# A two-layer bf16 matmul chain on eight cores: the second layer by seven block products in place of eight, with its results and half of the next input staged through device memory

**Trace summary.** How to read it: one execution, slowest core, us unless ns; L and a number is a source line. 1 busy time by engine, 2 the same in 40 slices (tenths; PEclk the granted TensorE clock), 3 DMA queues, 4 the chain that set the end, 5 groups by cost and what they waited for, 6 DMA issues and landing times.

```text
span 2091.4 us, 25126 instructions; the slowest of 8 cores (2080.4 to 2091.4 us)
## 1 busy us (share of the span) xinstructions
PE 1986.1 (95%) x9260; PEld 913.2 (44%) x9260; DVE 925.4 (44%) x1170; ACT 367.4 (18%) x536; POOL 169.3 (8%) x324
## 2 busy tenths in 40 slices
PE   3899999999999999999999999999999999999992
PEld 3433444444444444444443344444444444444452
DVE  5138865444432222222217965544443444444453
ACT  3222322111110000000032333111110000000022
POOL 3000000010001111111000000100010000000000
PEclk9799999999999999999999999999999999999996
DMA  9142445455576666666433345455559777777729
GB/s 176 32 96 111 81 81 90 82 87 95 91 139 126 124 133 131 125 132 131 96 56 134 68 81 91 81 90 92 90 102 189 147 141 157 146 142 156 150 72 287
DMA packets 84973, 242.16 MB, mean 116 GB/s; under 512 B 9451, under 2 KB 9709, under 8 KB 84721
## 3 DMA queue, kind: packets, MB, share of 16 engines
q0 software_dynamic: 46080, 151.02, 45.5%
q1 hardware_dynamic: 38614, 88.50, 12.6%
q10 hardware_dynamic: 160, 1.05, 0.2%
HBM read 332.16 MB, written 59.36 MB: 187 GB/s over the span
## 4 chain that ended last, share of the span: by engine, by line
PE 87%; DVE 6%; DMA 3%; issue 2%; ACT 1%; DVEq 0%; SPq 0%; ACTq 0%; POOLq 0%
PE ps L701 42%; PE ps L628 33%; PE ps L694 1%; DMA OUT<-B 1%; DVE A L972 1%; DMA W<-U 1%; DVE B L972 1%; PE ps L586 1%; DVE Cr L977 1%; PE ps L596 1%; PE ps L618 1%; PE ps L548 1%; PE ps L543 1%; PE ps L549 1%; DVE W L981 1%
## 5 line engine op out<-in xcount | busy, mean ns | idle before, releaser
L701 PE MATMUL ps<-B,W 128*128 128x512 bf16 x2048 | 452.6, 379 | 1.4 <-DMA W<-U 1.4
L701 PE MATMUL ps<-A,W 128*128 128x512 bf16 x2048 | 452.6, 379 | 0.3 <-DMA W<-U 0.3
L628 PE MATMUL ps<-Cr,W 128*128 128x512 bf16 x1536 | 348.1, 379 | 1.9 <-DVE Cr L977 1.3
L701 PEld LDWEIGHTS ps<-B,W 128*128 128x128 bf16 x2048 | 200.3, 98 | 243.2 <-issue 1.8
L701 PEld LDWEIGHTS ps<-A,W 128*128 128x128 bf16 x2048 | 200.3, 98 | 242.2 <-issue 0.8
L628 PE MATMUL ps<-B,W 128*128 128x512 bf16 x1024 | 230.6, 381 | 3.5 <-DVE cc L1029 2.1
L628 PE MATMUL ps<-A,W 128*128 128x512 bf16 x1024 | 228.9, 379 | 3.1 <-DVE cc L1029 1.7
L628 PEld LDWEIGHTS ps<-Cr,W 128*128 128x128 bf16 x1536 | 149.8, 98 | 184.7 <-issue 5.1
L981 DVE TENSOR_TENSOR W<-W 128x2048 bf16<-128x2048 bf16 x160 | 195.4, 1222 | 8.8 <-DMA W<-V 2.0
L1140 DVE TENSOR_TENSOR B<-ps,Cr 128x512 bf16<-128x512 f32 x64 | 44.2, 691 | 334.3 <-PE ps L701 334.3
L1140 DVE TENSOR_TENSOR A<-ps,Cr 128x512 bf16<-128x512 f32 x64 | 44.2, 691 | 257.7 <-PE ps L701 257.7
(11 more groups left out here) (319 smaller groups left out, 1453.1 us busy)
## 6 DMA issues: line engine op xcount, KB each, us to landing
W<-V POOLq DMA_DIRECT2D x128, 512.0 KB, 7.4
W<-U POOLq DMA_DIRECT2D x128, 512.0 KB, 7.3
Cr<-XD SPq DMA_DIRECT2D x64, 256.0 KB, 6.4
OUT<-B SPq DMA_DIRECT2D x32, 512.0 KB, 18.0
A<-u POOLq DMA_DIRECT2D x32, 256.0 KB, 27.1
XD<-A SPq DMA_DIRECT2D x32, 256.0 KB, 2.0
YD<-B SPq DMA_DIRECT2D x32, 256.0 KB, 7.7
B<-u POOLq DMA_DIRECT2D x32, 256.0 KB, 7.7
```

Source lines behind the costliest of these rows:

```text
L628: m = t.matmul(b, W[:, slot * 2048 + i * 128:slot * 2048 + i * 128 + 128], mov[:, 512 * i:512 * i + 512], start=(first and i == 0), stop=( ...
L701: m = t.matmul(o, W[:, w0:w0 + 128], cht(u, 16 * h + i, tb), start=(h == 0 and i == 0), stop=(h == 1 and i == 15), skip_group_check=True)
```

**Starting point.**

- time, median of 3 runs: 2094.12 us (2093.48 to 2378.67)
- profiled execution: 2092.93 us, span 2091.4 us on its slowest core
- spans of the eight cores: 2080.4 to 2091.4 us
- mean granted TensorE clock: 0.979 to 0.984
- TensorE busy: 1986.1 us, 95% of the span
- VectorE busy: 925.4 us, 44%
- ScalarE busy: 367.4 us, 18%
- chain that ended last: TensorE 87%, VectorE 6%, DMA 3%
- of it, second layer (L701) and first layer (L628): 42% and 33%

**Task.**

```python
x = layernorm(x + s4_convolution(x))          # x: (8 sequences, 2048 rows, 4096), fp32
W_eff = U * S @ Vh  +  (U4 * S4 * relu(D)) @ R @ Vh4      # (4096, 4096), the second term of rank 4
x = layernorm(x + x @ W_eff.T + bias)
# S4 kernel K: from the state matrices, by a Cauchy sum and an inverse FFT
# s4_convolution: causal convolution of each row with K along its 4096 elements, plus D * x
```

**Patch.** The second layer gets the block scheme of the first: 16 pairs of output chunks, each by seven products of 16 matmuls and four low-rank matmuls. VectorE makes five weight sums for each pair, sums of input blocks between the layers, and combines the products and the kept input in ten additions of 128 x 512. The results no longer stay in the large region: they are written to four staging tiles and stored to YD (half 0) or YD1 (24 of the 32 chunks of half 1), and these 24 are read back into region Cr at the end, before the turn. The first 16 chunks of the next u are loaded during the second layer of half 0, the other 16 after it. The tiles that hold the kept input, the sums and the squares move out of Cr into the region of the other half. Accumulator passes and squares are done on 1024 columns instead of 512. The cut diff:

```diff
+    R_ = [A, B]
+    xstg = [[R_[1 - p][:, 1024 * i:1024 * i + 1024] for i in range(3)] for p in range(2)]
+    yst = [[R_[1 - p][:, 3072 + 1024 * i:4096 + 1024 * i] for i in range(4)] for p in range(2)]
+    tmp = [R_[1 - p][:, 8192:10240].bitcast(F32) for p in range(2)]
+    TDx = [R_[1 - p][:, 10240:11264] for p in range(2)]
+    Qz = [[R_[1 - p][:, 11264 + 256 * i:11520 + 256 * i] for i in range(2)] for p in range(2)]
+    accs = [R_[1 - p][:, 12288:14336].bitcast(F32) for p in range(2)]
+    accq = [R_[1 - p][:, 14336:16384].bitcast(F32) for p in range(2)]
+    mean0 = A[:, 16384:18432].bitcast(F32)
+    rstd0 = A[:, 18432:20480].bitcast(F32)
+    ystg = [A[:, 20480 + 1024 * i:21504 + 1024 * i] for i in range(2)]
+    ostg = [A[:, 22528 + 2048 * i:24576 + 2048 * i].bitcast(F32) for i in range(2)]
...
+    def yfin(k):
+
+        if k % 16 < 12:
+            i = k if k < 12 else k - 4
+            return Cr[:, 1024 * i:1024 * i + 1024]
+        return ydst(1, 2 * (k % 16) + (k < 16))
...
+        for J in range(64):
+            if J == 32:
+
+                for k in range(16, NCH):
+                    if k == 16:
+                        g.wait_ge(dE2, e2(0, 15, Y_12))
+                    elif 19 <= k < 23:
+                        g.wait_ge(sYs[k - 19], 128)
+                        g.wait_ge(dAs, 32)
+                        g.wait_ge(dAq, 32)
+                    elif k == 26:
+                        g.wait_ge(pQ, 32)
+                    elif k == 28:
+                        g.wait_ge(pSt, 4)
+                    g.dma_start(out=ch(B, k), in_=IN["u"][1, k, :, :]).then_inc(sU[k // 2], 16)
+            src, j = (IN["V"], IN["U"])[J // 16 % 2], J % 16
...
+            if 16 <= J < 32:
+
+                k = J - 16
+                g.wait_ge(pP, pp(15, M4 if k < 8 else M5))
+                g.dma_start(out=ch(B, k), in_=IN["u"][1, k, :, :]).then_inc(sU[k // 2], 16)
...
+                for n, step in ((2 * j, Y_21), (2 * j + 1, Y_12)):
+                    if p and j == 15 and n % 2:
+                        break
+                    s.wait_ge(dE2, e2(p, j, step))
+                    if p == 0 or n < 24:
+                        s.dma_start(out=(YD1 if p else YD)[n // 2 + (16 if n % 2 == 0 else 0), :, :],
+                                    in_=ydst(p, n)).then_inc(sYs[n % 4], 16)
+                    if n + 3 < NCH:
+                        load_x(p, n + 3)
...
+        for i, m in enumerate((M1, M6, M7)):
+            s.wait_ge(pP, pp(63, m))
+            for k in [k for k in range(NCH) if k % 16 < 12][8 * i:8 * i + 8]:
+                s.dma_start(out=yfin(k), in_=YD1[k, :, :]).then_inc(sYr[i], 16)
...
-            for oc in range(NCH):
-                if oc == 0:
-                    t.wait_ge(dE, de(p, 14, E_11))
-                elif oc == 2:
-                    t.wait_ge(dE, de(p, 15, E_11))
-                elif oc >= 3:
-                    t.wait_ge(dY, 64 * p + 2 * (oc - 3) + 2)
-                g = oc // 8
-                for h in range(2):
-                    slot, landed = LOAD[p, "u", 2 * oc + h]
-                    t.wait_ge(sW[slot], landed)
-                    for tb in range(2):
-                        o = bank(2 * (oc % 3) + tb)
-                        if h == 1:
-                            if oc == 0 and tb == 0:
-                                t.wait_ge(sQl, 16 * p + 16)
-                                t.wait_ge(dTg, 4 * p + 4)
-                            t.matmul(o, Qst[:, (oc % 8) * 128:(oc % 8) * 128 + 128],
-                                     TDg[g][:, tb * 512:tb * 512 + 512], start=False,
-                                     stop=False, skip_group_check=True)
-                        for i in range(16):
-                            w0 = slot * 2048 + i * 128
-                            if oc == 0 and h == 0 and tb == 0 and i == 15:
-                                t.wait_ge(dE, de(p, 15, E_11))
-                            m = t.matmul(o, W[:, w0:w0 + 128], cht(u, 16 * h + i, tb),
-                                         start=(h == 0 and i == 0), stop=(h == 1 and i == 15),
-                                         skip_group_check=True)
-                        m.then_inc(pP, 1)
+                product(sl["a12"], bB, part(V7), False, True, sums(0, j, "v7"))
+
+
+            def low(j, a, b):
+                return (Qz[p][j % 2][:, 128 * a:128 * a + 128], TDx[p][:, 512 * b:512 * b + 512])
+
+            def add_low(b, l):
+                t.matmul(b, l[0], l[1], start=False, stop=True, skip_group_check=True).then_inc(pQ, 1)
+            for j in range(16):
+                J = 32 * p + 16 + j
+                sl = slots(J)
+                bA, bB, bC, bD = [bank(4 * (j % 2) + i) for i in range(4)]
+                t.wait_ge(sW[sl["a11"]], LOAD[J, "a11"])
+                if j < 2:
+                    t.wait_ge(dE, de(p, 14 + j, E_11))
+                else:
+                    t.wait_ge(dE2, e2(p, j - 2, Y_12))
+                product(sl["a11"], bA, block(0, 1), True, False, sums(1, j, "d12"))
+                if j:
+                    t.wait_ge(dE2, e2(p, j - 1, Y_Q2))
+                    add_low(bank(4 * ((j - 1) % 2)), low(j - 1, 0, 1))
+                t.wait_ge(dW, dw(J, W1))
+                product(sl["w1"], bB, part(V1), True, False, sums(1, j, "v1"))
+                t.wait_ge(dW, dw(J, W2))
+                product(sl["w2"], bC, block(0, 0), True, False)
+                t.wait_ge(dW, dw(J, W6))
+                t.wait_ge(sQl[j % 2], 128 * p + 16 * (j // 2) + 16)
+                if j == 0:
+                    t.wait_ge(dTd, p + 1)
+                product(sl["a21"], bD, part(V6), True, False, sums(1, j, "v6"), low(j, 1, 1))
+                t.wait_ge(sW[sl["a22"]], LOAD[J, "a22"])
+                t.wait_ge(dE2, e2(p, j, Y_Z))
+                product(sl["a22"], bC, block(1, 0), False, True, sums(1, j, "d21"))
+                t.wait_ge(dW, dw(J, W5))
+                t.wait_ge(aE2, a2(p, j, E_M3))
+                product(sl["w2"], bA, block(1, 1), False, True)
+                t.wait_ge(dE2, e2(p, j, Y_Q))
+                add_low(bC, low(j, 1, 0))
+                t.wait_ge(dW, dw(J, W7))
+                t.wait_ge(aE2, a2(p, j, E_M1))
+                product(sl["a12"], bB, part(V7), False, True, sums(1, j, "v7"), low(j, 0, 0))
+            t.wait_ge(dE2, e2(p, 15, Y_Q2))
+            add_low(bank(4), low(15, 0, 1))
...
+            v.wait_ge(dE, de(p, 15, E_11))
+            block_sums(V6, (0, 0), (0, 1), OP.add, (3,))
+            v.wait_ge(dX, SUMS[p, 1, "v6", 3])
+            block_sums((0, 1), (0, 1), (16, 1), OP.subtract, (3,))
+            block_sums(V1, (0, 0), (16, 1), OP.add, (3,))
+            w_2_6(J)
+            block_sums(V7, (16, 0), (16, 1), OP.add)
...
+            def first_out(k):
+
+                if k == 0:
+                    v.wait_ge(sLl, 32)
+                v.wait_ge(sYl[k % 2], 16 * (k // 2 + 1))
+                if k >= 2:
+                    v.wait_ge(sOs[k % 2], 16 * (k // 2))
+                v.tensor_tensor(ostg[k % 2], ystg[k % 2], mean0, OP.subtract).then_inc(dS, 1)
+                v.wait_ge(dS, k + 1)
+                v.tensor_tensor(ostg[k % 2], ostg[k % 2], rstd0, OP.mult).then_inc(dO, 1)
+            for j in range(16):
+                J = 32 * p + 16 + j
+                bA, bB, bC, bD = [bank(4 * (j % 2) + i) for i in range(4)]
+                na, nb = 2 * j, 2 * j + 1
+                xa, xb = xstg[p][na % 3], xstg[p][nb % 3]
+                if j:
+                    w_2_6(J)
+                    y_12(j - 1)
+                    y_sum(na - 2)
+                    y_square(na - 2)
+                    y_sum(nb - 2)
+                    if p:
+                        first_out(2 * j)
+                v.wait_ge(aE2, a2(p, j, E_M3))
+                v.wait_ge(pP, pp(J, M2))
+                v.tensor_tensor(m3, m3, bC, OP.subtract).then_inc(dE2, 1)
+                v.wait_ge(aE2, a2(p, j, E_M1))
+                v.wait_ge(dE2, e2(p, j, Y_Z))
+                v.tensor_tensor(vv, vv, m3, OP.add).then_inc(dE2, 1)
+                x_landed(na)
+                v.wait_ge(dE2, e2(p, j, Y_P))
+                v.tensor_tensor(vv, vv, xa[:, 512:1024], OP.add).then_inc(dE2, 1)
+                if j == 0:
+                    v.wait_ge(dX, SUMS[p, 1, "v7", 3])
+                    block_sums((16, 0), (16, 0), (0, 0), OP.subtract)
+                    v.wait_ge(sSl, 16 * p + 16)
+                    v.tensor_scalar(accq[p], accq[p], EPS * 32.0, None, OP.mult).then_inc(dIn, 1)
+                w_5_7(J)
+                y_free(na)
+                v.wait_ge(pP, pp(J, M6))
+                v.wait_ge(dE2, e2(p, j, Y_PX))
+                v.tensor_tensor(ydst(p, na)[:, 512:1024], bD, vv, OP.add).then_inc(dE2, 1)
+                if j:
+                    y_square(nb - 2)
+                v.wait_ge(pP, pp(J, M4))
+                v.tensor_tensor(m3, m3, bC, OP.add).then_inc(dE2, 1)
+                if p and j == 0:
```

(161 more changed lines are left out.)

395 lines of the change are left out of this document (178 added, 217 removed).

**Forecast.** The prediction took TensorE to bound the second layer (busy 470.64 of 472 us) and summed 2094 - 111 + 4 + 6 + 10 + 3 + 12 = 2018 us, range 1998 to 2048.

**After the run.** The edit saved 3.1% of the run time.

The changed kernel takes 2029.79 us (median of 4 runs, 2027.59 to 2030.28), against 2094.12 us: a ratio of 0.9692, with a 95% interval of 0.9669 to 0.9716. The profiled execution has a span of 2026.0 us on its slowest core (2009.3 to 2026.0 over the eight). A few runs of most kernels were slow, with the cores of one die at a lower granted clock; the ratios, and the differences given as a range, leave them out. From here on, half 0 and half 1 are the two halves of a core's rows, and a step is one pair of output chunks.

The account below looks back on a forecast made before the run.

Parts of the forecast that it names:

- 35 us given back: Over the whole kernel, the losses set against the 111 us gain: 4 + 6 + 10 + 3 + 12 us.
- VectorE's work in half 1: Second layer, each step: 22.8 us of VectorE work fits in 25.0 with some 2 us to spare; 4 us lost.
- slower weight loads: Second layer of half 1: transfers' share rises from 0.72 to about 0.88, so weight loads take longer; 6 us lost.
- 512 matmuls fewer: Second layer, both halves: 1856 matmuls per half for 2112, all on the path, 0.216 us each; 111 us less.
- Sums between the layers: Between the layers: about four VectorE passes of 1.22 us stand before or inside the first product; 5 us lost twice.
- Late loads of the next u: At the next convolution, which takes the loads in order: late loads cost 3 us.
- The read-back at the end: At the end: 24 chunks (6.3 MB) return in 22 us at 282 GB/s, about 10 hidden; 12 us lost.
- The strongest way to the other side: Second layer: each of 32 steps loses 3.5 us, the end takes 20; 2094 to 2115 us, no separate chance given.

**Where the prediction held, and the step that failed.**

The change made the kernel 64 us faster (2094.12 to 2029.79 us, ratio 0.9692), because TensorE bounds it and has 512 matmuls of 0.216 us less in the second layer. The forecast was 2018 us in a range of 1998 to 2048, by a gain of 111 us and 35 us given back. The gain was right and 46 us came back. What failed is the step that put VectorE's work in half 1 at 4 us and slower weight loads at 6 us, each by itself: the two stand in one ring, which cost about 22 us. (Half 0 and half 1 are the two halves of a core's rows, and the second layer is done once for each. A step is one pair of output chunks.)

- **512 matmuls fewer are worth 111 us on the path.** Right. TensorE was busy 470.64 of 472 us there, and a steady step of half 0 takes 25.03 us for 116 matmuls with no wait. With 16 matmuls per step put back and all else as changed, the kernel took 2118.23 us, 88 us more than changed and 24 us more than before: the whole gain is TensorE time, and the scheme around it is a cost.
- **VectorE in the step of half 1, 4 us, and slower weight loads, 6 us.** This is the step that failed: about 22 us together. (A product is 16 matmuls; Z is VectorE's first combination of a step's products, which TensorE's product M4 waits for.) The prediction compared VectorE's work with the step (22.8 of 25.0 us, with 2 us to spare at the tightest wait) and forecast the transfers' share at 0.88, one after the other. But they stand in one ring: Z of a step releases a weight sum, that releases three weight loads in a row, the last of these lands 11.28 us later, and VectorE needs it ahead of 8.9 us of work that ends in the next Z. In the step that was read this ring takes 25.81 us, 26.3 us on average, and TensorE's step is 25.03. Three runs show it. With two passes of 1.2 us, which normalise a chunk of half 0's output, moved behind the weight sums, out of the ring, the same work and bytes took 2017.37 us, 12 to 16 us less, and TensorE's waits at Z fell from 11.0 us to none (2.8 us came up at the combination after it). With 1.9 us of work per step taken away outside the ring, at the normalising of the other chunks, they stayed (10.9 us), and nothing was won (2034.54 us at the lowest). With a step of 28.49 us the steady waits vanished, and the time rose 22 us less than by the matmuls put back. VectorE's share (0.80) and the transfers' (0.75, and not 0.88) showed none of this. That loads get slower was right: the last of the three lands after 11.9 us in half 1 and after 9.3 us in half 0 (medians of the slowest core), where the ring is not felt. No run takes the slower loads away alone, so how the 22 us split between them and the two passes stays open. Of the 22, some 4 us are one step in which GpSimd issued the loads 2.5 us late, for a reason that the profile doesn't show.
- **Sums between the layers, 5 us twice.** The place was right, the size too small: with these sums cut to 16 of 512 columns the kernel took 2015.84 us, 13 to 16 us less. The prediction counted the four passes in front of the first product and not what follows a late one: two more waits for weight sums that stand behind the other sums, and a product of 4.44 instead of 3.62 us after the pause, at a mean granted clock of 0.79. The Trainium skill (VectorE: DVE Perf Modes, the perf-mode tier table) has 1224 ns for such a sum over 2048 bf16 elements; the traces have 1221 and 1222 ns, so the price of a pass was known and the count of passes on the path wasn't.
- **Late loads of the next u, 3 us.** Nothing: convolution and first layer of half 1 took 507.89 us for 508.56. The convolution takes chunks in order, and the last sixteen landed in time.
- **The read-back at the end, 12 us.** 3 us between the two slowest cores (73.53 for 70.46 us from the last matmul of the layers to the end), but some 10 us on the median core (74.8 for 64.9). So the term was nearly right, and the measured time got off with 3 us only because the slowest core of the kernel before had the longest end of all eight, which the prediction had no reason to count on. The rate in it was a little low: the 24 reads are issued from 1951.55 us on, once the last step's results are there, and the last lands at 1972.28 us, which is 20.7 us for the forecast 22. Rates (last column, GB/s) over the reads, then in the output stage:

```profile
1952.00:1964.00 12.00, 6.43 (x35) 5.93 (x33) 6.25 (x8) 1.47 (x2) 0.00 (x0) 0.63 0.92 300
1964.00:1972.00 8.00, 3.34 (x21) 3.02 (x21) 1.95 (x4) 2.75 (x5) 0.00 (x0) 0.50 1.05 393
...
1985.00:2005.00 20.00, 9.46 (x95) 8.02 (x92) 10.44 (x15) 8.80 (x13) 0.00 (x0) 0.78 1.04 302
```

- **The strongest way to the other side**, each of 32 steps losing a product's time because VectorE and the transfers block each other in turn, was the right mechanism at a fifth of the size, and in half 1 alone.

The terms by the runs, for the slowest cores: 2094 - 110.5 + 22 (ring and loads) + 18 (transitions, from the two stretches: 9 in half 0, and about 9 of half 1's 32) + 3 (end) + 1.5 (before the second layer) = 2028 us. The split of half 1's 32 us between the transition and the ring is by subtraction, and a longer step also hides some of the transition's waits for weight sums, so it is not better than some 3 us. The last two terms depend on which cores are compared. That the forecast came within 12 us is partly luck: the ring and the transitions were 20 us too low, the end and the loads of u 12 us too high.

**What to carry to other kernels.**

Where an engine's work releases a load that the same engine will wait for, don't compare its busy time with the step: add up the ring, from an operation to itself one step later, issues and landing included, and compare that with the step. What stands in the ring but not in its dependences may be moved behind the release; here that cost nothing and was worth 12 to 16 us. And when a stage is cut short, a ring that the longer step hid can come into play: the same steps with 3.5 us more of TensorE showed next to no wait. A second lesson is on the metric: with the slowest of eight cores as the measure, a stretch that varies by 9 us from core to core (the end, 61.7 to 70.5 us) has to be read on all of them before a difference is put down to the change.

**What the runs showed of the hardware.**

How long a load takes to land depended on what ran beside it. In the second layer of half 1 the last three weight loads of a step (a22, a12 and a21), 512 KB each, leave within 1.3 us, and the last lands after 11.1 us (changed kernel run again, median over the steps and then over the cores). With the two passes moved out of the ring it leaves up to 3.7 us behind the first and lands after 9.7 us; in half 0, also 3.7 us behind and with fewer other transfers (a share of 0.65 for 0.75), after 8.5 us. The median over all loads of U on the page is 8.0 us and hides the one that matters.

Transfers at the same share of the engines (1.03 to 1.05) moved between 302 and 393 GB/s: 393 in 1964 to 1972 us, the end of the read-back, 302 in the output stage from 1985 to 2005 us. It isn't reads against stores, since 8 us of stores alone (2012 to 2020 us) ran at 388 GB/s. The Trainium skill (DMA: Bandwidth & Descriptors, Specifications) puts the limit of the memory per core at about 358 GB/s, half of what a stack gives to its two cores; both stretches of 8 us lie above it on this core, so the measurement decides here. No run shows what the neighbouring core moved meanwhile, so why stays open.
